# Short stages of identity products on TensorE, placed in the first and last blocks of a pipelined RWKV and FP4 kernel

### What is the reference?

```python
# cut to what matters
mod = (silu(c) @ wmod).reshape(2, 6, 1, -1)          # sa, ca, ga, sb, cb, gb
h = layernorm(x) * (1 + ca) + sa
for i in range(2):                                    # two layers
    h = h + time_mix(ln(h, ln1_w[i]), p[i])
    h = h + channel_mix(ln(h, ln2_w[i]), p[i])
x = x + ga * ln(h, ln_out_w)
h = layernorm(x) * (1 + cb) + sb
x = x + gb * ffn(h)

def time_mix(x, p):                                   # 4 heads of 64
    sx = shift(x) - x
    m = tanh((x + sx * x_maa) @ tm_w1)                # 5 groups of 32, each @ tm_w2
    wx, kx, vx, rx, gx = [x + sx * (maa_f + m_f @ tm_w2[f]) for f in range(5)]
    r, k, v, g = sigmoid(rx @ Wr), kx @ Wk, vx @ Wv, silu(gx @ Wg)
    w = exp(-exp(time_decay + tanh(wx @ td_w1) @ td_w2))
    # per token: out = r (state + u k v); state = state * w + k v
    return (groupnorm(wkv(r, k, v, w, u)) * gn_w + gn_b) * g @ Wo

def channel_mix(x, p):
    k = square(relu((x + sx * ck_maa) @ cWk))         # 256 -> 768
    return sigmoid((x + sx * cr_maa) @ cWr) * (k @ cWv)

def ffn(x):                                           # 256 -> 704 -> 256
    q = quantise to FP4 and back, in blocks of 16
    return q(silu(q(x) @ q(w_gate).T) * (q(x) @ q(w_up).T)) @ q(w_down).T
```

### What was edited?

TensorE gets thirteen more stages, warm.0 to warm.12, as stream 7. Stage n multiplies the 128 x 128 identity by itself, as often as WARM says, into the first 128 columns of a PSUM bank that WARM names too, after a wait for that bank's last content to have been read. Nobody reads the products and no semaphore is raised. Five stages (6, 9, 6, 1 and 4 products) stand in the time mix of the first block, two (6 and 6) later in the fill, and six (2, 1, 2, 9, 13 and 2) in the drain: 67 products. The lists of the other engines stay as they were.

```diff
+WARM = [(7, 6), (7, 9), (7, 6), (7, 1), (5, 4), (7, 6), (7, 6), (6, 2), (6, 1), (7, 2), (7, 9), (7, 13), (5, 2)]
...
+    PE: """0/0 turn.tm; 0/5 mods; 0/0 mix mf.0 mf.1 mf.3 mf.2 pw1 pk pr pw2 lev.1 pv lev.2; 0/7 warm.0; 0/0 lev.3 pg lev.4; 0/7
+        warm.1; 0/0 lev.5 lev.6; 0/7 warm.2; 0/0 kt so ov; 0/7 warm.3; 0/0 yt; 0/6 wt.0.0; 0/7 warm.4; 0/0 wo; 0/6 wt.0.1; 0/2
+        turn.cm ck.0; 1/0 turn.tm; 0/2 ck.1; 1/0 mix; 0/2 ck.2 cr; 1/0 mf.0 mf.1; 0/2 cv; 1/0 mf.3 mf.2 pw1 pk pr pw2 lev.1 pv
...
+        0/1 lev.6; 1/2 cr; 0/1 kt; 2/0 mf.3 mf.2; 0/1 so; 2/0 pw1; 0/1 ov; 2/0 pk pr pw2; 0/1 yt; 1/2 cv; 0/1 wo; 2/0 lev.1
+        pv; 0/7 warm.5; 2/0 lev.2; 0/3 turn.cm; 1/1 turn.tm; 2/0 lev.3 pg; 1/1 mix; 2/0 lev.4; 1/1 mf.0 mf.1 mf.3 mf.2; 2/0
...
+        2/0 wo; 1/1 pv lev.2; 2/2 turn.cm; 1/1 lev.3; 0/7 warm.6; 1/1 pg; 2/2 ck.0; 1/1 lev.4; 3/0 turn.tm; 2/2 ck.1 ck.2; 3/0
...
+        -2/1 kt so ov yt; -1/2 cv; -2/1 wo; -3/4 xt; 0/7 warm.7; -3/4 gu.0.0; -1/1 turn.tm; -3/4 gu.0.1; -2/3 turn.cm; -1/1
+        mix mf.0 mf.1 mf.3 mf.2; -2/3 ck.0 ck.1; -1/1 pw1 pk; -2/3 ck.2; -1/1 pr pw2; -3/4 ht.0 gu.1.0 gu.1.1; -1/1 lev.1 pv
+        lev.2; -2/3 cr cv; -1/1 lev.3 pg lev.4; -3/4 ht.1; -1/1 lev.5; -3/4 dn; -1/1 lev.6 kt so ov yt wo; -2/4 xt gu.0.0;
+        -1/3 turn.cm; 0/7 warm.8; -2/4 gu.0.1; -1/3 ck.0 ck.1 ck.2; -2/4 ht.0 gu.1.0 gu.1.1; -1/3 cr cv; -2/4 ht.1 dn; -1/4
...
+    streams.append([("warm", n) for n in range(len(WARM))])
...
-    if kind in ("centre", "norm", "abs", "grid"):
+    if kind in ("centre", "norm", "abs", "grid", "warm"):
...
                 place((i, *home), ks)
+        if kind == "warm":
+            BEFORE[i, b, kind, arg, "idle"] = [last[WARM[arg][0]]]
         if kind == "wt":
...
+            def warm(i, b, n):
+                k, count = WARM[n]
+                for bank_, times in BEFORE[i, b, "warm", n, "idle"]:
+                    pe.wait_ge(free[bank_], times)
+                for _ in range(count):
+                    pe.matmul(ps[k][:, 0:P], ident[:, :], ident[:, :], start=True, stop=True)
...
-                     "ht": ht, "dn": dn, "mods": mods, "wt": weights_turn}
+                     "ht": ht, "dn": dn, "mods": mods, "wt": weights_turn, "warm": warm}
```

More of the change, by code:

```diff
@@ new lines @@
+    PE: """0/0 turn.tm; 0/5 mods; 0/0 mix mf.0 mf.1 mf.3 mf.2 pw1 pk pr pw2 lev.1 pv lev.2; 0/7 warm.0; 0/0 lev.3 pg lev.4; 0/7
+        warm.1; 0/0 lev.5 lev.6; 0/7 warm.2; 0/0 kt so ov; 0/7 warm.3; 0/0 yt; 0/6 wt.0.0; 0/7 warm.4; 0/0 wo; 0/6 wt.0.1; 0/2
+        turn.cm ck.0; 1/0 turn.tm; 0/2 ck.1; 1/0 mix; 0/2 ck.2 cr; 1/0 mf.0 mf.1; 0/2 cv; 1/0 mf.3 mf.2 pw1 pk pr pw2 lev.1 pv
+        lev.2; 0/1 turn.tm; 0/6 wt.1.0; 1/0 lev.3 pg lev.4; 0/1 mix mf.0 mf.1 mf.3; 0/6 wt.1.1; 1/0 lev.5; 0/1 mf.2 pw1 pk;
+        1/0 lev.6; 0/1 pr; 1/0 kt so ov; 0/1 pw2; 1/0 yt; 0/1 lev.1 pv; 1/0 wo; 0/6 wt.2.0; 0/1 lev.2; 0/6 wt.2.1; 0/1 lev.3;
+        0/6 wt.2.2; 1/2 turn.cm; 0/1 pg; 1/2 ck.0; 2/0 turn.tm; 1/2 ck.1 ck.2; 0/1 lev.4; 2/0 mix; 0/1 lev.5; 2/0 mf.0 mf.1;
+        0/1 lev.6; 1/2 cr; 0/1 kt; 2/0 mf.3 mf.2; 0/1 so; 2/0 pw1; 0/1 ov; 2/0 pk pr pw2; 0/1 yt; 1/2 cv; 0/1 wo; 2/0 lev.1
+        pv; 0/7 warm.5; 2/0 lev.2; 0/3 turn.cm; 1/1 turn.tm; 2/0 lev.3 pg; 1/1 mix; 2/0 lev.4; 1/1 mf.0 mf.1 mf.3 mf.2; 2/0
+        lev.5; 0/3 ck.0; 1/1 pw1; 2/0 lev.6; 0/3 ck.1; 1/1 pk pr pw2; 2/0 kt so ov; 0/3 ck.2 cr; 1/1 lev.1; 2/0 yt; 0/3 cv;
+        2/0 wo; 1/1 pv lev.2; 2/2 turn.cm; 1/1 lev.3; 0/7 warm.6; 1/1 pg; 2/2 ck.0; 1/1 lev.4; 3/0 turn.tm; 2/2 ck.1 ck.2; 3/0
+        mix; 1/1 lev.5; 3/0 mf.0 mf.1 mf.3 mf.2; 1/1 lev.6; 2/2 cr; 1/1 kt; 3/0 pw1; 1/1 so ov; 3/0 pk pr pw2; 1/1 yt; 2/2 cv;
+        1/1 wo; 0/4 xt; 3/0 lev.1; 0/4 gu.0.0; 3/0 pv; 2/1 turn.tm; 3/0 lev.2; 0/4 gu.0.1; 3/0 lev.3; 1/3 turn.cm; 2/1 mix
+        mf.0 mf.1 mf.3 mf.2; 3/0 pg; 1/3 ck.0; 3/0 lev.4; 1/3 ck.1; 2/1 pw1; 3/0 lev.5; 2/1 pk pr; 0/4 ht.0; 3/0 lev.6; 2/1
+        pw2; 3/0 kt; 0/4 gu.1.0; 3/0 so ov; 1/3 ck.2; 0/4 gu.1.1; 2/1 lev.1; 3/0 yt; 1/3 cr cv; 3/0 wo; 2/1 pv lev.2; 0/4
+        ht.1; 2/1 lev.3; 3/2 turn.cm; 0/4 dn; 2/1 pg; 3/2 ck.0; 4/0 turn.tm; 2/1 lev.4; 3/2 ck.1 ck.2; 4/0 mix; 2/1 lev.5; 4/0
+        mf.0 mf.1 mf.3 mf.2; 2/1 lev.6; 3/2 cr; 2/1 kt; 4/0 pw1; 2/1 so ov; 4/0 pk pr pw2; 2/1 yt; 3/2 cv; 2/1 wo; 1/4 xt; 4/0
+        lev.1; 1/4 gu.0.0; 4/0 pv lev.2; 3/1 turn.tm; 1/4 gu.0.1; 4/0 lev.3; 2/3 turn.cm; 4/0 pg; 3/1 mix mf.0 mf.1 mf.3 mf.2;
+        4/0 lev.4; 2/3 ck.0; 3/1 pw1; 2/3 ck.1; 3/1 pk pr; 4/0 lev.5; 1/4 ht.0; 4/0 lev.6; 1/4 gu.1.0; 4/0 kt; 3/1 pw2; 4/0 so
+        ov; 2/3 ck.2""",
@@ L111 @@
         -2/1 lev.3 pg; -4/4 ht.1; -2/1 lev.4; -1/2 turn.cm; -4/4 dn; -2/1 lev.5; -1/2 ck.0 ck.1; -2/1 lev.6; -1/2 ck.2 cr;
[L112 to L116, removed]
+        -2/1 kt so ov yt; -1/2 cv; -2/1 wo; -3/4 xt; 0/7 warm.7; -3/4 gu.0.0; -1/1 turn.tm; -3/4 gu.0.1; -2/3 turn.cm; -1/1
+        mix mf.0 mf.1 mf.3 mf.2; -2/3 ck.0 ck.1; -1/1 pw1 pk; -2/3 ck.2; -1/1 pr pw2; -3/4 ht.0 gu.1.0 gu.1.1; -1/1 lev.1 pv
+        lev.2; -2/3 cr cv; -1/1 lev.3 pg lev.4; -3/4 ht.1; -1/1 lev.5; -3/4 dn; -1/1 lev.6 kt so ov yt wo; -2/4 xt gu.0.0;
+        -1/3 turn.cm; 0/7 warm.8; -2/4 gu.0.1; -1/3 ck.0 ck.1 ck.2; -2/4 ht.0 gu.1.0 gu.1.1; -1/3 cr cv; -2/4 ht.1 dn; -1/4
+        xt; 0/7 warm.9; -1/4 gu.0.0 gu.0.1 ht.0 gu.1.0 gu.1.1; 0/7 warm.10 warm.11; -1/4 ht.1; 0/7 warm.12; -1/4 dn""",
     DVE: """-6/1 lev.3; -4/0 h0 lna.tm; -5/2 cmix; -4/0 lnb.tm; -8/4 dn; -7/4 lna.out lnb.out; -6/1 pg; -4/0 mix; -6/1 lev.4; -7/4
```

### What did one profiled run look like?

One profiled execution on the slowest core, in us unless ns is written; L12 is line 12 of the kernel. 1 busy time (PEld: TensorE's weight loads), 2 busy tenths in 40 slices (PEclk: granted clock), 3 DMA queues, 4 the chain that ended last, 5 costly groups with the idle time before them and its releaser, 6 DMA issues.

```text
span 2991.6 us, 78855 instructions
## 1 busy us (share of the span) xinstructions
PE 2765.8 (92%) x32829; PEld 2201.4 (74%) x32829; DVE 2360.4 (79%) x5345; ACT 1382.2 (46%) x2771; POOL 1283.5 (43%) x1457
## 2 busy tenths in 40 slices
PE   5789999999999999999999999999999999999875
PEld 3567777777777777777777777777777777777653
DVE  5756888888888888888888888888888888888664
ACT  1344444544454454455445545545554444454331
POOL 3344444445444444544444444444444444444320
PEclk7789999999999999999999999999999999999997
DMA  4000000000000000000000000000000000000000
GB/s 149 14 5 9 13 12 5 9 12 12 12 12 12 5 9 13 12 12 12 12 5 12 9 12 12 12 12 9 9 9 12 12 12 12 5 9 12 8 8 7
DMA packets 36831, 41.51 MB, mean 14 GB/s; under 512 B 3272, under 2 KB 35200, under 8 KB 36480
## 3 DMA queue, kind: packets, MB, share of 16 engines
q1 hardware_dynamic: 35696, 36.32, 3.8%
q10 hardware_dynamic: 784, 0.16, 0.0%
HBM read 28.08 MB, written 8.39 MB: 12 GB/s over the span
## 4 chain that ended last, share of the span: by engine, by line
PE 61%; DVE 22%; ACT 8%; issue 5%; POOL 3%; ACTq 0%; DVEq 0%; DMA 0%; POOLq 0%
PE ps_all L1444 10%; PE ps_all L1256 9%; PE ps_all L1264 8%; PE ps_all L1458 6%; PE ps_all L1495 5%; PE ps_all L1477 5%; PE ps_all L1362 4%; DVE sxrk L1125 3%; DVE att L1131 2%; PE ps_all L1248 2%; DVE stats L1023 2%; ACT mixin L911 2%; DVE chan L1069 2%; PE ps_all L1294 2%; PE ps_all L1388 1%
## 5 line engine op out<-in xcount | busy, mean ns | idle before, releaser
L753 POOL TENSOR_TENSOR mixin<-mixin,hT_tm 128x512 f32<-128x512 f32 x320 | 390.3, 1230 | 354.5 <-DVE mixin L1090 354.3
L1444 PE MATMUL ps_all<-chan,cwk 128*128 128x256 f32 x1536 | 374.7, 390 | 8.3 <-DVE chan L1069 5.4
L1125 DVE TENSOR_TENSOR sxrk<-sxrk,dec 128x512 f32<-128x512 f32 x384 | 273.9, 713 | 97.0 <-PE ps_all L1362 93.9
L1458 PE MATMUL ps_all<-cwv,chan 128*128 128x256 f32 x1536 | 343.3, 380 | 0.0
L1444 PEld LDWEIGHTS ps_all<-chan,cwk 128*128 128x128 f32 x1536 | 283.4, 191 | 63.2 <-issue 20.3
L1458 PEld LDWEIGHTS ps_all<-cwv,chan 128*128 128x128 f32 x1536 | 290.1, 191 | 38.6 <-ACT chan L853 0.3
L733 POOL TENSOR_TENSOR rstd<-var,powc 128x2 f32<-128x2 f32 x224 | 188.3, 841 | 241.1 <-DVE var L1029 240.1
L1090 DVE SCALAR_TENSOR_TENSOR mixin<-ps_all,vcol,sxrk 128x256 f32<-128x256 f32 x640 | 269.9, 475 | 21.1 <-PE ps_all L1294 10.9
L1362 PEld LDWEIGHTS ps_all<-sxrk 64*64 64x64 f32 x10240 | 170.1, 130 | 137.5 <-issue 137.4
L1362 PE MATMUL ps_all<-sxrk 64*64 64x32 f32 x10240 | 202.8, 217 | 43.1 <-DVE att L1131 39.8
L772 POOL TENSOR_TENSOR lora<-S,dec 128x256 f32<-128x256 f32 x128 | 91.1, 712 | 352.0 <-DVE S L1140 351.3
(11 more groups left out here) (183 smaller groups left out, 6275.4 us busy)
## 6 DMA issues: line engine op xcount, KB each, us to landing
xin<-in_L_attn_x_dram SPq DMA_DIRECT2D x32, 256.0 KB, 2.7
tok<-in_L_attn_x_dram SPq DMA_DIRECT2D x32, 256.0 KB, 2.7
out_dram<-x SPq DMA_DIRECT2D x32, 256.0 KB, 2.1
cwk<-in_L_attn_cWk_dram SPq DMA_DIRECT2D x2, 768.0 KB, 7.8
cwv<-in_L_attn_cWv_dram SPq DMA_DIRECT2D x2, 768.0 KB, 9.9
ffn_work<-in_L_wmod_dram SPq DMA_DIRECT2D x2, 512.0 KB, 5.3
tok<-in_L_ffn_w_down_dram SPq DMA_DIRECT2D x1, 704.0 KB, 4.3
tok<-in_L_ffn_w_gate_dram SPq DMA_DIRECT2D x1, 640.0 KB, 8.1
```

Source lines behind the costliest of these rows:

```text
L753: pool.tensor_tensor(m, m, hT["tm", l][:, :, :, 1:P + 1].rearrange("p k c t -> p (k c) t"), ALU.add).then_inc(ev["mixed"][b], 1)
L1125: v.tensor_tensor(rko, rko, t, ALU.mult).then_inc(ev["rk_lev"][b], 1)
L1444: ins = pe.matmul(bank(b, "ck", lj, "k")[:, m * TT:(m + 1) * TT], cwk[:, l, k, n:n + P], k_in[:, k, :], start=(k == 0), stop=(k == KC - 1))
L1458: ins = pe.matmul(bank(b, "cv", l, "v")[:, c * D:(c + 1) * D], relu[t // 2][:, t % 2, c * P:(c + 1) * P], cwv[:, l, t, :], start=(t == 0), ...
```

### How long did it take before?

| | |
|---|---|
| time, median of 3 runs | 2996.9 us (2995.78 to 2999.09) |
| profiled execution | 2993.3 us, its span 2991.6 us |
| TensorE busy | 2765.8 us (92%), 32829 products |
| VectorE / ScalarE / GpSimd busy | 79% / 46% / 43% |
| chain that ended last | TensorE 61%, VectorE 22%, ScalarE 8%, GpSimd 3% |
| mean granted TensorE clock | 0.977 |

### Faster or slower?

The kernel needs nearly the same time, 0.17% less.

| | before | after |
|---|---|---|
| time, median of 22 runs each, measured together | 2996.61 us (2992.63 to 3001.22) | 2990.82 us (2987.89 to 2994.38) |
| ratio | | 0.9983, 95% interval 0.9977 to 0.9989 |
| profiled execution, span | 2991.6 us | 2992.0 us |
| TensorE busy, instructions | 2765.8 us, 32829 | 2776.9 us, 32963 |

The medians differ by 5.8 us (0.19%); by the ratio it is 5.1 us (0.0017 x 2996.6), between 3.3 and 6.9. The two profiled executions don't show it: their spans differ by 0.4 us the other way. The one of the kernel before took 2993.3 us, 3.3 under its median, and the one of the kernel after 2993.7 us, 2.9 over its median. They have to be compared stretch by stretch.

The account below looks back on a forecast made before the run. TensorE was taken to carry the kernel (busy 92% of the span, 61% of the chain of waits). Terms: -4.5 (fill) - 2.5 - 0.5 (drain) + 0.5 (delays) = -7 us, giving 2990 us, between 2983 and 2997.

Parts of the forecast that it names:

- the fill's term: First block, 57 to 90 us: keeping the clock up wins 4.5 us, about half of up to 8 us at stake.
- 0.5 us of delays: Added products overrunning waits, such as nine in the 1.3 us gaps between levels, take back about 0.5 us.
- the milder case: The drain gains but the fill doesn't: within 0.2%, near 2994 us; chance of any result within 0.2%: 0.39.
- The drain's terms: End of kernel: 2.5 us under last transposes and last down projection, and 0.5 us from the other drain stages.
- the large one: Drain: last transposes 0.9 instead of 1.51 us, last down projection 5.42 instead of 7.34; 2.5 us, all on the end.
- the small one: Drain: the other stages, apart from those ahead of the last transposes, may give 0.5 us.
- one serial chain: First block: levels, key transpose, state products, turn and output projection follow serially, so up to 8 us are at stake.
- the price of a product: A 128-column product on TensorE takes 0.21 us at the low clock, 0.11 at the high; 67 add 7 to 14 us.
- the 1.6 us that it was to give: First block's output projection: with the clock kept up it loses 1.6 us, part of the fill's 8 us at stake.

### Why the direction was right and the fill's term was too large

The forecast was 7 us faster, from 4.5 us in the fill, 2.5 us under the last transposes and the last down projection, 0.5 us elsewhere in the drain, less 0.5 us of delays. Measured were 5.8 us by the medians (2996.61 to 2990.82), 5.1 by the ratio 0.9983 (3.3 to 6.9). That is inside the stated range of 2983 to 2997 us, but the outcome given the larger chance, faster by over 0.2% (0.54), did not come: 0.17% lies within 0.2% (0.39). In the traces the drain gained and the fill gave 0.8 us where 4.5 were forecast. That is nearly the milder case that the forecast put near 2994 us, and the terms as measured add up to 3.2 us, about its gain. That the time came out within 1 us of the forecast 2990 is therefore in part luck.

**Main cause.** Identity products in TensorE's last long wait keep its clock at 2.4 GHz through the work that ends the kernel. With only the 9, 13 and 2 products around the last transposes added, these took 0.85 us instead of 1.51 and the last down projection 5.42 instead of 7.34, and the stretch from the last transposes to the end took 11.7 us instead of 14.2. The granted clock from 2975 to 2990 us (TensorE busy first, granted clock third from the end) is the first line in the kernel before and the second with these three stages:

```profile
2975.00:2990.00 15.00, 8.85 (x30) 7.00 (x30) 2.91 (x4) 0.87 (x2) 1.26 (x1) 0.72 0.00 1
2975.00:2990.00 15.00, 12.74 (x82) 10.86 (x80) 6.33 (x11) 1.91 (x4) 0.00 (x0) 1.00 0.00 0
```

The stretch to the end is steady from execution to execution: 11.7 to 11.8 us in the three kernels with these full-width stages, 14.1 to 14.2 in the four without. These three stages alone took the kernel to 2993.7 us beside 2997.0, ratio 0.9992 (0.9983 to 1.0001), an interval that includes 1. With all six stages of the drain and none of the fill it took 2991.4, ratio 0.9985 (0.9977 to 0.9994), 4.5 us by the ratio, about as much as the whole change; 2.4 us of that are placed by the traces.

**That it is the clock** and not the order of instructions is shown by the same thirteen stages with products 8 columns wide instead of 128: the granted clock from 60 to 80 us was 0.59 instead of 0.93, the clock from 2975 to 2990 us was 0.66 instead of 0.98, the last down projection took 6.86 us instead of 5.42, and the kernel took 3001.7 us, 0.18% more than before. The kernel with the drain's stages alone, which adds nothing in the fill, also had 0.59 from 60 to 80 us, so the narrow products raised the clock no further than one execution differs from another. The Trainium skill, TensorE: Matmul & The Clock Gate, "What's actually happening", says that "the default state is throttled, and activity releases the throttle", and that the gate goes by how busy TensorE has been. On activity these traces agree: with full-width products in the waits the clock from 60 to 80 us was 0.93 instead of 0.50. The first 10 us of the profile before, ahead of TensorE's first products, are shown at 1.00, though. On busy time the measurement differs: TensorE was busy for 17.4 of those 20 us at 0.59 with narrow products, and for 11.8 of them at 0.93 with full width.

**The drain's terms: the large one right, the small one not shown.** Forecast 2.5 us under the last transposes and down projection; the stretch shortened by 14.17 - 11.80 = 2.4 us. Forecast 0.5 us for the other stages; from the last block's first transposes to its last ones it was 31.0 and 30.8 us in the two kernels that have them at full width, and 31.5, 31.0, 31.8, 31.6 and 31.5 in five without them: 0.6 us between the means. But with the whole change the first gate and up projections of this stretch took 2.69 and 2.23 us, and 2.69 and 2.22 in a kernel with no stage in the drain at all; only with the drain's stages alone were they faster, 2.31 and 1.35. So it is not shown that the stages gave the 0.6 us.

**The fill's term: too large, the step that failed.** The forecast took levels, gate projection, key transpose, state products, turn and output projection of the first block as one serial chain with 8 us at stake, and half of it won. From the second level to the turn for the channel mix the kernel took 36.75 us before and 35.37 after: 1.4 us. With the fill's stages alone it was 36.73 in its profiled execution, with half the products 35.99; four kernels without stages there have 36.5 to 37.2. So the average gain is about 0.8 us.

Split at the key transposes, the stretch shows a steady gain and an unsteady loss. These are the key transposes and the output turn, first in the kernel before, then in the kernel after:

```profile
71.20 1.09 PE L1376 MATMUL ps_all<-ident,sxrk 128*128 128x128 f32 x4 [0.96 <-DVE sxrk L1125]
80.50 1.09 PE L1248 MATMUL ps_all<-ident,mixin 128*128 128x128 f32 x4 [4.17 <-DVE mixin L1151]
```

```profile
72.01 0.60 PE L1388 MATMUL ps_all<-ident,sxrk 128*128 128x128 f32 x4
79.58 1.08 PE L1260 MATMUL ps_all<-ident,mixin 128*128 128x128 f32 x4 [3.76 <-DVE mixin L1156]
```

 From the key transposes to the output turn it was 7.57 us with the whole change, 7.57 with the fill's stages alone and 7.60 with half the products, and 9.30 in all four kernels without stages there: 1.7 us won (key transposes 0.60 instead of 1.09 us, state-output products 0.69 instead of 1.14, the state products between them faster too). From the second level to the key transposes it was 15.05, 16.56 and 15.40 us with the stages, and 14.75 before and 14.2 to 15.2 in the other three without: here the products cost 0.3 to 1.8 us against the kernel before. Three things kept the gain so far below the forecast:

1. The gate projection was not on the path. This is VectorE's timeline in the kernel before:

```profile
57.86 0.71 DVE L1131 COPY_PREDICATED att<-masks,ps_all 128x256 f32<-128x256 uint8 x1
58.37 1.78 DVE L586 SCALAR_TENSOR_TENSOR mixin<-sxrk,mixin 128x1536 f32<-128x1536 f32 x1
60.19 1.76 DVE L588 SCALAR_TENSOR_TENSOR mixin<-sxrk,mixin 128x1536 f32<-128x1536 f32 x1
61.98 1.76 DVE L591 TENSOR_TENSOR ffn_work<-mixin,xres 128x1536 f32<-128x1536 f32 x1
63.66 0.68 DVE L1125 TENSOR_TENSOR sxrk<-sxrk,dec 128x512 f32<-128x512 f32 x1
```

and the same in the kernel after:

```profile
58.44 0.71 DVE L1136 COPY_PREDICATED att<-masks,ps_all 128x256 f32<-128x256 uint8 x1
58.96 1.78 DVE L591 SCALAR_TENSOR_TENSOR mixin<-sxrk,mixin 128x1536 f32<-128x1536 f32 x1
60.77 1.76 DVE L593 SCALAR_TENSOR_TENSOR mixin<-sxrk,mixin 128x1536 f32<-128x1536 f32 x1
62.56 1.76 DVE L596 TENSOR_TENSOR ffn_work<-mixin,xres 128x1536 f32<-128x1536 f32 x1
64.24 0.68 DVE L1130 TENSOR_TENSOR sxrk<-sxrk,dec 128x512 f32<-128x512 f32 x1
```

Between the masks of the second and the third level VectorE works through three operations of 1.76 to 1.78 us each on the weights' quantisation, without a pause. The projection ended at 59.73 + 3.78 = 63.51 before, just ahead of VectorE's next step at 63.66. With the faster clock it ended near 63.2, and the step came at 64.24: 5.80 us behind the mask in both kernels. The 1.8 us of the projection and the third level's own 0.3 us were lost in that wait, and so was the overrun of the six products ahead of the third level.

2. The products cost double, and overran. The forecast halved the 0.226 us of a 256-column instruction and called it the price of a product, but each product shows as two MATMUL instructions of 128 columns (a transpose as one): six products took 2.93 us when the clock was low, nine 3.48, against 1.3 and 1.9 in the forecast. Where the clock did rise in time nine took 2.27 us, still more than the 1.3 us wait. The fifth level's mask step came 69.02 - 66.20 = 2.82 us behind the fourth's, 2.38 before.

3. The clock was not held for the output projection. It took 3.49 us with the stages (3.45 before), although four identity products were put ahead of it; the 1.6 us that it was to give never came.

The two later stages of the fill raised the clock on the spot (0.66 to 1.00 from 210 to 220 us) and won 1.06 us there, but at 299 us it could no longer be told from the spread, and alone they gave a ratio of 1.0000 (0.9991 to 1.0009).

**The delays: too small.** 0.5 us was allowed. With the whole change the fifth level started 2.80 us behind the fourth, where an execution at the high clock with nothing added between them had 1.97: 0.8 us for the nine products alone. It was 2.0 us (4.37 against 2.38) in the kernel that had the fill's stages only, where the nine products ran at the low clock.

**What stays open.** The traces place 2.4 us in the drain and about 0.8 in the first block, 3.2 together, and 0.6 more whose cause isn't shown. The whole kernel gained 5.8 us by the medians and 3.3 to 6.9 by the ratio, so about 2 us are unplaced. The kernel with the fill's stages only took 2.7 us less than before, ratio 0.9990 (0.9981 to 0.9999), where the first block of its profiled execution shows no gain (36.73 against 36.75) and its late stages none. Nor does the whole fill stand out at its end: from the second level to the transposes near 299 us it was 241.7, 242.3 and 240.5 us in the three kernels with full-width stages in the first block, and 242.9, 241.7, 243.2 and 242.5 in the four without. The profiled spans add up so: against the kernel before, the one after stands at +0.5 us at the second level, -1.4 to the channel turn, +0.2 to 299 us, +4.0 from there to the last block's first transposes, -0.5 to its last ones and -2.4 to the end, which is +0.4. The +4.0 stands where at most three products were added, and single executions differ by as much there (2646.6 to 2651.2 us), so one profiled execution of each can't close the gap: it was not settled.

### To carry to other kernels

Where one engine's clock falls in waits, look for the last long wait ahead of work that nothing can overlap: filling it with 24 products gave 2.4 us here, while 26 products in the waits of the first block's chain gave 1.4 us in one execution and nothing in another. Price filler by the instructions that the profile shows for one product, at the low clock, and let it end before the wait does. And before counting a faster stage as a gain, look at what the engine that receives it is doing at that moment: here VectorE was busy for 5.3 us with other work.

### What was not expected of the hardware?

- Narrow products were not cheap: 12 instructions of 8 columns took 2.73 us in the first block at the low clock, 12 of 128 columns 2.93 us, with the same 128 x 128 weight loads. TensorE was busy and the clock stayed low.
- The moment at which the clock changes differs between executions of the same instructions. In the drain the stretch between the second layer's last output turn and the last block's first transposes took 61.02 us before and 62.56 after; of eight kernels' profiled executions, six took 61.0 us and ran the first gate projection of that stretch in 1.42 us, two took 62.6 and ran it in 2.69. Of the two, one had no change in that stretch.
- From the transposes near 299 us to the last block's first ones, where at most two stages (three products) stand, near its end, profiled executions took 2646.6 (before) to 2651.2 us (fill alone), and 2650.6 with the whole change: 4.0 us more than before, which hides the gain in the two profiled spans.
